# All three gates of a graph GRU by seven products of quarters, with another order of products, copies and low parts

## The chip, the cores and the metric

The kernel runs on one NeuronCore of a Trainium2 chip. In this kernel TensorE (PE) multiplies matrices into banks of PSUM, VectorE (DVE) and ScalarE (ACT) work on banks and on tiles in SBUF, GpSimd (POOL) on tiles in SBUF, and SyncE (SP) issues the DMAs. Each engine has its own list of instructions, and waits for the others by semaphores. The metric is the device time of one execution in microseconds, as the median of three runs.

## What is computed

32 graphs of 512 nodes with 256 features are normalised, passed through ReLU and then through three layers of a gated graph network:

```python
A = (adj != 0).astype(x.dtype)
h = relu(layernorm(x))
for i in range(3):
    m = einsum('bnd,de->bne', h, weight[i])
    aggr = einsum('bst,bsd->btd', A, m)
    gi = aggr @ w_ih.T + b_ih
    gh = h @ w_hh.T + b_hh
    r = sigmoid(i_r + h_r)
    z = sigmoid(i_z + h_z)
    n = tanh(i_n + r * h_n)
    h = (1 - z) * n + z * h
return x + h
```

## The kernel before

The three weight products `weight[i] @ w_ih.T` are made once at the start (`wx`), so a layer aggregates the state itself and multiplies the aggregate (`agg`) and the state (`h`) by 256x256 blocks of `wx` and `wh`, one per gate. Every f32 operand is split into a high and a low f16 part, and a product is three matmuls: high by high, high by low, low by high. ScalarE makes the high parts, VectorE the low part of the aggregate, GpSimd all other low parts.

An item is one layer of one graph. Graphs are worked on in pairs; a pair p has six items q = 0 to 5, layer q // 2 of graph m = q % 2, so that the end of one graph's item (gates, new state, its transposes by DMA) lies beside the other graph's item on TensorE. There are 16 pairs, 96 items. The first pair has its own code at the start; pairs 1 to 14 are a loop on VectorE, ScalarE and GpSimd and are written out on TensorE and SyncE.

State and aggregate lie transposed: 128 partitions by two feature halves (d) by 512 nodes. The products of gates r and z are not done as four quarter products each but as a scheme of seven, in which sums of weight quarters (`form_*`, `s3_*`) meet sums of halves of the data (`t_sb` with `t_hi`, `t_lo`, made by `t1_sum` L742, `t32_sum` L748 and L751, `t4_sum` L757). The seven products are collected in the banks `a_ps`, `b_ps` and `p_ps`; ScalarE copies one (`copy_m1` L574) into `b_ps`, another to SBUF (`copy_m5` L579), and VectorE adds that where it is needed (`shared_sum` L818, L823). A quarter product of all halves is `block_product` (L1049 to L1053), 12 matmuls of 256 columns, of which an item has 84. The candidate n is not in the scheme: `candidate` (L1032 to L1034) makes `hn_ps` and `in_ps` in 24 matmuls of 512 columns. The aggregation is 16 matmuls of 512 columns (L1074, L1076).

The order of work is written by hand, as the function `item` of each engine. VectorE, in the item after, weighs the new state: `weigh` (L782 difference to the old state, L787 times z) and `renew` (L795). ScalarE then makes its high part (`state_hi` L540), GpSimd its low part (`state_lo` L429), and SyncE transposes both back to node order (`turn_h` L331), before the graph's next aggregation.

For a graph's first layer the state comes from the normalisation: GpSimd makes its low part (`ln_lo` L459), SyncE turns both parts (`turn_h0`), and GpSimd adds the turned parts to the f32 state (`sum_h0` L423, in item 0 for graph 1 of the pair and in item 5 for graph 0 of the next), on which VectorE's first difference of the coming item waits (`t1_sum` L742). Two more things are done on the side: the mask of the next pair (`make_mask` L716, items 4 and 5) and the output sum of the last pair (`fin_sum` L465 on GpSimd, `add_out` L725 on VectorE, items 1 and 2).

## Time and profile before

| | us |
|---|---|
| runs (three) | 1754.31, 1754.87, 1754.95 |
| median | 1754.87 |
| the profiled execution, its own time | 1754.06 |
| its span, first to last instruction | 1752.2 |
| granted clock of TensorE, mean | 0.997 |

The profile is of one execution. Busy shares are of the span; a matmul's shown time includes its way through the array, so that the distance of two starts, and not the shown time, is what one costs in a row. A wait is shown as idle time ahead of an instruction with the engine that released it.

### The profile page before, as it was taken

What the parts mean: (1) busy time and instruction counts of PE and PEld (TensorE: products, weight loads), DVE (VectorE), ACT (ScalarE), POOL (GpSimd) and SP (SyncE); (2) the same over time, 40 slices, a digit from 0 to 9 for tenths busy, and PEclk for the clock granted to TensorE, in tenths of its full rate; (3) what the DMA queues carried; (4) which work ended last, traced back from release to release, by engine and by line L of the source; (5) the groups of instructions that cost most, each with busy time, mean ns of one, the idle gap of its engine ahead of it and who ended that gap; (6) DMA issues with size and microseconds to landing.
All of it is one profiled execution on the core that took longest, in us unless ns stands there. A gap on an engine that the chain in (4) does not pass through costs nothing.

```text
span 1752.2 us, 31907 instructions
## 1 busy us (share of the span) xinstructions
PE 1734.8 (99%) x12007; PEld 1179.9 (67%) x12007; DVE 1416.5 (81%) x1922; ACT 1162.6 (66%) x2012; POOL 1066.3 (61%) x626
## 2 busy tenths in 40 slices
PE   8999999999999999999999999999999999999998
PEld 5667666666666666766666666666676666666665
DVE  6887878788787888888878788787878788788776
ACT  6676666766667676675766667666676666757665
POOL 4667475665656656566474665757566566565644
PEclk9999999999999999999999999999999999999999
DMA  5434243443523333333333343434343343333231
GB/s 156 103 73 109 73 80 102 82 99 79 114 65 87 90 98 96 89 68 104 90 96 86 67 114 76 106 73 89 93 85 97 85 108 72 86 91 74 44 83 48
DMA packets 337851, 154.53 MB, mean 88 GB/s; under 512 B 270672, under 2 KB 321104, under 8 KB 337744
## 3 DMA queue, kind: packets, MB, share of 16 engines
q1 hardware_dynamic: 337744, 152.88, 36.6%
q8 instruction: 95, 1.56, 0.4%
q14 instruction: 12, 0.10, 0.0%
HBM read 69.47 MB, written 16.78 MB: 49 GB/s over the span
## 4 chain that ended last, share of the span: by engine, by line
PE 97%; DVE 1%; DMA 1%; POOL 1%; SPq 0%; issue 0%; ACT 0%; DVEq 0%
PE agg_ps L1076 9%; PE agg_ps L1074 9%; PE b_ps L1049 7%; PE b_ps L1053 7%; PE b_ps L1051 7%; PE p_ps L1049 5%; PE p_ps L1053 5%; PE p_ps L1051 5%; PE a_ps L1049 5%; PE a_ps L1053 5%; PE hn_ps L1032 5%; PE a_ps L1051 5%; PE hn_ps L1033 5%; PE hn_ps L1034 5%; PE in_ps L1032 2%; PE in_ps L1033 2%
## 5 line engine op out<-in xcount | busy, mean ns | idle before, releaser
L441 POOL TENSOR_TENSOR t_lo<-t_sb,t_hi 128x512 f16<-128x512 f32 x288 | 438.8, 1538 | 297.4 <-ACT t_hi L550 297.3
L435 POOL TENSOR_TENSOR t_lo<-t_sb,t_hi 128x512 f16<-128x512 f32 x96 | 153.7, 1601 | 334.5 <-ACT t_hi L545 334.5
L1074 PE MATMUL agg_ps<-mask,nat_hi 128*128 128x512 f16 x768 | 291.2, 379 | 0.0
L1076 PE MATMUL agg_ps<-mask,nat_lo 128*128 128x512 f16 x768 | 291.1, 379 | 0.0
L429 POOL TENSOR_TENSOR hT_lo<-hT,hT_hi 128x1024 f16<-128x1024 f32 x95 | 226.1, 2380 | 15.2 <-ACT hT_hi L540 7.8
L823 DVE TENSOR_TENSOR stage<-b_ps,stage 128x512 f32<-128x512 f32 x96 | 66.3, 691 | 200.7 <-PE b_ps L1053 200.7
L550 ACT ACTIVATE t_hi<-t_sb 128x512 f16<-128x512 f32 x288 | 169.2, 619 | 86.5 <-DVE t_sb L751 86.5
L593 ACT ACTIVATE n_sb<-n_sb,bih_sb,gate_unscale 128x512 f32<-128x512 f32 x192 | 145.8, 806 | 78.9 <-DVE n_sb L776 78.9
L787 DVE TENSOR_TENSOR r_sb<-z_sb,r_sb 128x1024 f32<-128x1024 f32 x95 | 166.4, 1751 | 32.0 <-ACT z_sb L561 31.9
L540 ACT ACTIVATE hT_hi<-hT 128x1024 f16<-128x1024 f32 x95 | 100.4, 1057 | 124.2 <-DVE hT L795 124.2
L795 DVE SCALAR_TENSOR_TENSOR hT<-n_sb,r_sb 128x1024 f32<-128x1024 f32 x95 | 177.1, 1864 | 0.0
L561 ACT ACTIVATE z_sb<-stage,bsum,gate_unscale 128x256 f32<-128x256 f32 x192 | 104.9, 593 | 86.2 <-DVE stage L823 86.1
L555 ACT ACTIVATE r_sb<-a_ps,bsum,gate_unscale 128x256 f32<-128x256 f32 x192 | 97.1, 556 | 94.1 <-PE a_ps L1053 94.1
L1032 PE MATMUL hn_ps<-hT_hi,wh_hi 128*128 128x512 f16 x384 | 146.3, 381 | 0.0
L1033 PE MATMUL hn_ps<-hT_lo,wh_hi 128*128 128x512 f16 x384 | 146.2, 381 | 0.0
L1034 PE MATMUL hn_ps<-hT_hi,wh_lo 128*128 128x512 f16 x384 | 146.1, 380 | 0.0
L769 DVE SCALAR_TENSOR_TENSOR n_sb<-hn_ps,bhn,r_sb 128x512 f32<-128x512 f32 x192 | 134.4, 741 | 0.1
L782 DVE SCALAR_TENSOR_TENSOR r_sb<-n_sb,hT 128x1024 f32<-128x1024 f32 x95 | 116.3, 1224 | 21.8 <-ACT n_sb L593 20.1
L1076 PEld LDWEIGHTS agg_ps<-mask,nat_lo 128*128 128x128 f16 x768 | 75.1, 98 | 80.6 <-issue 0.2
L1074 PEld LDWEIGHTS agg_ps<-mask,nat_hi 128*128 128x128 f16 x768 | 75.1, 98 | 80.5
L762 DVE SCALAR_TENSOR_TENSOR agg_lo<-agg_ps,agg_hi 128x512 f16<-128x512 f32 x192 | 122.9, 681 | 0.0
L818 DVE TENSOR_TENSOR p_ps<-b_ps,stage 128x512 f32<-128x512 f32 x96 | 67.1, 699 | 55.9 <-PE b_ps L1053 55.5
(153 smaller groups left out, 5186.6 us busy)
## 6 DMA issues: line engine op xcount, KB each, us to landing
adj_in<-adj SPq DMA_DIRECT2D x32, 1024.0 KB, 7.6
x_in<-x SPq DMA_DIRECT2D x32, 512.0 KB, 4.0
x_out<-x SPq DMA_DIRECT2D x32, 512.0 KB, 4.9
out<-x_out SPq DMA_DIRECT2D x31, 512.0 KB, 3.1
nat_hi<-hT_hi SPq DMA_TRANSPOSE x64, 3.1
nat_lo<-hT_lo SPq DMA_TRANSPOSE x64, 3.1
stage<-w_t SPq DMA_DIRECT2D x3, 256.0 KB, 5.7
stage<-wih_t SPq DMA_DIRECT2D x2, 384.0 KB, 4.0
```

What stands on the lines that cost most here:

```text
L429: pool.tensor_tensor(hT_lo[m][(l + 1) % 2][:, :, :], hT[m][:, :, :], hT_hi[m][(l + 1) % 2][:, :, :], ALU.subtract).then_inc(h_lo_ready, 1)
L441: pool.tensor_tensor(t_lo[:, k, :, :], t_sb[:, k, :, :], t_hi[:, k, :, :], ALU.subtract).then_inc(t_lo_ready, 1)
L550: act.activation(t_hi[:, k, :, :], t_sb[:, k, :, :], ACT.Copy).then_inc(t_hi_ready, 1)
L795: dve.scalar_tensor_tensor(out=hT[m][:, :, :], in0=n_sb[:, :, :], scalar=H_SCALE, in1=dif_sb[:, :, :], op0=ALU.mult, op1=ALU.subtract).the ...
L1032: pe.matmul(dst, w_hi[:, d, :], x_hi[:, d, :], start=d == 0, stop=False)
L1033: pe.matmul(dst, w_hi[:, d, :], x_lo[:, d, :], start=False, stop=False)
L1034: last = pe.matmul(dst, w_lo[:, d, :], x_hi[:, d, :], start=False, stop=d == DC - 1)
L1049: pe.matmul(dst[:, c, :], w_hi[:, d, cols], x_hi[:, d, :], start=start and c == 0 and d == 0, stop=False, skip_group_check=True)
L1051: pe.matmul(dst[:, c, :], w_hi[:, d, cols], x_lo[:, d, :], start=False, stop=False, skip_group_check=True)
L1053: last = pe.matmul(dst[:, c, :], w_lo[:, d, cols], x_hi[:, d, :], start=False, stop=d == DC - 1, skip_group_check=True)
L1074: pe.matmul(agg_ps[:, j, :], nat_hi[m][:, j, c, :], mask[m][:, c, :], start=c == 0, stop=False)
L1076: mm = pe.matmul(agg_ps[:, j, :], nat_lo[m][:, j, c, :], mask[m][:, c, :], start=False, stop=c == SC - 1)
```

## The change

The candidate joins r and z: each of the seven quarter products now takes all three gates, split by state and aggregate. The seven products have quarters of the 256x256 blocks as weights (`A11`, `A12`, `A22` and the sums `S1` to `S4`, 128x128 each, for three gates), and four sums each of data quarters: `th_sb` of the state, `ta_sb` of the aggregate, 256 columns. r and z of one product are made together (`rz`, 6 matmuls), the candidate's two parts apart (`cand_h` and `cand_a`, 3 each), all of 256 columns. Each has its own banks: `a_ps`, `b_ps`, `p_ps` for r and z, `an_ps`, `bn_ps`, `pn_ps` for the candidate, and so copies and sums of its own (`copy_m1n`, `copy_m5n`, `shared_sum_n`, `corner_sum_n`). Gates, candidate steps and tanh of a quarter are at the end of an item and at the front of the next one. The f32 state of the first layer has a place of its own (`h0T`, in `prod_sb`). The weight sums are made for all gates in the first pair.

Cut to its core (the items of the four engines and what they call there):

```diff
-            def block_product(dst, w_hi, w_lo, x_hi, x_lo, start=False):
-                for c in range(DC):
-                    cols = slice(c * P, (c + 1) * P)
-                    for d in range(DC):
...
+            def weigh_block(dst, slots, gates, w_hi, w_lo, x_hi, x_lo, start=False):
+                for s, g in zip(slots, gates):
+                    pe.matmul(dst[:, s, :], w_hi[:, g, :], x_hi, start=start and s == slots[0], stop=False,
+                              skip_group_check=True)
+                    pe.matmul(dst[:, s, :], w_hi[:, g, :], x_lo, start=False, stop=False, skip_group_check=True)
+                    last = pe.matmul(dst[:, s, :], w_lo[:, g, :], x_hi, start=False, stop=True, skip_group_check=True)
+                return last
...
+                    rz(a_ps, wh_hi, wh_lo, A11, *h11, begin=True)
+                    rz(p_ps, wh_hi, wh_lo, S1, *th[T1], begin=True)
+                    pe.wait_ge(agg_lo_ready, halves(p, q, 0))
+                    rz(a_ps, wxh, wxl, A11, *a11).then_inc(m1_ready, 1)
+                    pe.wait_ge(pre_ready[0][0], items(*ended))
+                    cand_h(an_ps, A11, *h11, begin=True)
+                    pe.wait_ge(pre_ready[0][1], items(*ended))
+                    cand_h(pn_ps, S1, *th[T1], begin=True)
+                    cand_a(an_ps, A11, *a11).then_inc(m1n_ready, 1)
+                    rz(p_ps, wxh, wxl, S1, *ta[T1]).then_inc(m5_ready, 1)
+                    cand_a(pn_ps, S1, *ta[T1]).then_inc(m5n_ready, 1)
+                    pe.wait_ge(m1_copied, items(p, q))
...
+                pe.wait_ge(m1n_copied, items(p, q))
+                cand_h(bn_ps, S2, *th[T2])
...
+                pe.wait_ge(u4_ready, items(p, q))
+                pe.wait_ge(ta_lo_ready[T3], items(p, q))
+                rz(b_ps, wh_hi, wh_lo, S3, *th[T3])
+                rz(b_ps, wxh, wxl, S3, *ta[T3]).then_inc(u3_ready, 1)
+                pe.wait_ge(u4n_ready, items(p, q))
+                cand_h(bn_ps, S3, *th[T3])
+                cand_a(bn_ps, S3, *ta[T3]).then_inc(u3n_ready, 1)
...
             def item(p, q, first, last):
                 l, m = q // 2, q % 2
-                t_low(p, q, 1)
-                t_low(p, q, 2)
-                state_lo(*before(p, q))
-                t_low(p, q, 3)
...
-                if q == 0:
-                    sum_h0(p, 1)
-                if q == ITEMS - 1 and not last:
-                    sum_h0(p + 1, 0)
+                th24_low(p, q)
+                ta_low(p, q, T1)
+                ta_low(p, q, T2)
+                ta_low(p, q, T3)
+                if q == 0:
+                    sum_h0(p, 1)
+                if q == ITEMS - 1 and not last:
+                    sum_h0(p + 1, 0)
+                state_lo(*before(p, q))
+                ta_low(p, q, T4)
+                if q < ITEMS - 1 or not last:
+                    th13_low(*following(p, q))
+                if q < 2 and not first:
+                    fin_sum(p - 1, m)
+                if l == LAYERS - 1 and not last:
+                    ln_lo(p + 1, m)
...
+                ta1_sum(p, q)
+                gate_n(*ended, 1, 0, bn_ps)
+                pre_n(*ended, 1, 0, bn_ps)
+                low_agg(p, q, 0)
+                ta2_sum(p, q)
+                ta3_sum(p, q)
+                low_agg(p, q, 1)
+                ta4_sum(p, q)
+                weigh(*ended, first)
+                renew(*ended, first)
+                shared_sum(p, q)
+                if q < ITEMS - 1 or not last:
+                    dve.wait_ge(th13_lo_ready, items(p, q))
+                    th13_sum(*coming, early)
+                shared_sum_n(p, q)
+                gate_n(p, q, 0, 0, an_ps)
+                pre_n(p, q, 0, 0, an_ps)
+                if offset:
+                    ln_offset(p + 1, (q - 1) // 3 if not first else (q - 2) // 2)
+                corner_sum(p, q)
+                corner_sum_n(p, q)
...
+                if q in (1, 2) and not first:
+                    add_half(q - 1, 0)
+                pre_n(p, q, 1, 1, c22n_sb)
...
+                gate_n(p, q, 0, 1, pn_ps)
+                pre_n(p, q, 0, 1, pn_ps)
...
+                if l == LAYERS - 1 and not last:
+                    make_mask(m)
+                if q in (1, 2) and not first:
+                    add_half(q - 1, 1)
...
+                r_gate(b_ps, 1, 0)
+                agg_high_first(p, q)
+                th24_high(p, q)
+                ta_high(p, q, T1)
+                agg_high_second(p, q)
+                tanh(1)
+                z_gate(b_ps, 1, 0)
+                copy_m1(p, q)
+                ta_high(p, q, T2)
+                copy_m5(p, q)
+                copy_m1n(p, q)
+                copy_m5n(p, q)
+                ta_high(p, q, T4)
+                ta_high(p, q, T3)
+                state_hi(*ended, first)
+                r_gate(a_ps, 0, 0)
+                z_gate(a_ps, 0, 0)
```

How the change moves instructions shows at two places, both in the loop over pairs, in the first item of a pair. GpSimd before, from the state's low part (L429) to the low part of the coming item's first difference (L435); L423 is the sum of the first state:

```order
L429 TENSOR_TENSOR hT_lo_1<-hT,hT_hi_1 128x1024 [waits h_hi_ready]
L440 REGISTER_ALU
L441 TENSOR_TENSOR t_lo<-t_sb,t_hi 128x512 [waits t_hi_ready]
L414 ISA
L415 TENSOR_TENSOR ln_rstd<-ln_ve,minus_half 128x4 [waits ln_eps_added]
L464 REGISTER_ALU
L465 TENSOR_TENSOR ln_y<-fin_hi,fin_lo 128x1024 [waits fin_turned0]
L422 ISA [waits h_lo_ready]
L423 TENSOR_TENSOR hT<-hT_hi_0,hT_lo_0 128x1024 [waits turned1]
L435 TENSOR_TENSOR t_lo<-t_sb,t_hi 128x512 [waits t1_hi_ready]
```

GpSimd now, from the third agg low part (`ta_hi_ready1` is T3) to the output sum; L470 is the sum of the first state, L476 the state's low part:

```order
L482 TENSOR_TENSOR ta_lo<-ta_sb,ta_hi 128x256 [waits ta_hi_ready1]
L468 ISA
L469 ISA [waits h_new]
L470 TENSOR_TENSOR prod_sb<-hT_hi_0,hT_lo_0 128x1024 [waits turned1]
L475 REGISTER_ALU
L476 TENSOR_TENSOR hT_lo_1<-hT,hT_hi_1 128x1024 [waits h_hi_ready]
L482 TENSOR_TENSOR ta_lo<-ta_sb,ta_hi 128x256 [waits ta_hi_ready3]
L488 TENSOR_TENSOR th_lo<-th_sb,th_hi 128x512 [waits th13_hi_ready]
L523 REGISTER_ALU
L524 TENSOR_TENSOR ln_y<-fin_hi,fin_lo 128x1024 [waits fin_turned0]
```

The sum has moved from behind the output sum to ahead of the state's low part and behind the third agg low part. VectorE before, from the second bank sum (L823) to the end of the item; L742 is the difference that waits for the first state's sum:

```order
L823 TENSOR_TENSOR stage<-b_ps,stage 128x512 [waits u3_ready]
L768 REGISTER_ALU [waits r2_sig,r1_sig]
L769 SCALAR_TENSOR_TENSOR n_sb<-hn_ps,bhn,r_sb 128x512 [waits hn_ready] x2
L776 TENSOR_TENSOR n_sb<-in_ps,n_sb 128x512 [waits gated,in_ready]
L776 TENSOR_TENSOR n_sb<-agg_ps,n_sb 128x512 [waits gated,in_ready]
L706 TENSOR_SCALAR ln_rs<-ln_rstd 128x4 [waits ln_rstd_ready]
L712 SCALAR_TENSOR_TENSOR ln_nb<-ln_mv,ln_rs 128x4 [waits ln_rs_ready]
L741 ISA [waits t1_lo_ready]
L742 TENSOR_TENSOR t_sb<-hT 128x512 [waits h0_summed]
L782 SCALAR_TENSOR_TENSOR r_sb<-n_sb,hT 128x1024 [waits n_tanh]
L787 TENSOR_TENSOR r_sb<-z_sb,r_sb 128x1024 [waits dif_ready,z1_sig,z2_sig]
```

VectorE now, from the state's update (L988) to the two corner sums; L906 is the difference that waits for the first state's sum, L1010 and L1016 are the bank sums of r and z and of the candidate:

```order
L988 SCALAR_TENSOR_TENSOR hT<-n_sb,r_sb 128x1024 [waits h_lo_ready]
L1010 TENSOR_TENSOR p_ps<-b_ps,stage 128x512 [waits m5_copied,u2_ready]
L902 ISA [waits th13_lo_ready]
L906 TENSOR_TENSOR th_sb<-prod_sb 128x512 [waits h0_summed]
L1016 TENSOR_TENSOR pn_ps<-bn_ps,stage 128x512 [waits m5n_copied,u2n_ready]
L957 SCALAR_TENSOR_TENSOR n_sb<-an_ps,bhn,r_sb 128x256 [waits r_sig00,n11_ready]
L963 TENSOR_TENSOR n_sb<-an_ps,n_sb 128x256 [waits gated00]
L1021 TENSOR_TENSOR stage<-b_ps,stage 128x512 [waits u3_ready]
L1026 TENSOR_TENSOR c22n_sb<-bn_ps,stage 128x512 [waits u3n_ready]
```

The difference has moved from behind all that the item's gates need to between the two bank sums.

## Rows read from the trace of the kernel before

**Rows 1.** The page: busy time by engine; the chain's shares by engine.

```profile
PE 1734.8 (99%) x12007; PEld 1179.9 (67%) x12007; DVE 1416.5 (81%) x1922; ACT 1162.6 (66%) x2012; POOL 1066.3 (61%) x626
...
PE 97%; DVE 1%; DMA 1%; POOL 1%; SPq 0%; issue 0%; ACT 0%; DVEq 0%
```

**Rows 2.** TensorE in order of time: start us, us, line, operation, shapes, count.

```profile
903.40 0.27 PE L1049 MATMUL b_ps<-t_hi,wx_hi 128*128 128x256 f16 x1
...
904.71 0.38 PE L1074 MATMUL agg_ps<-mask,nat_hi 128*128 128x512 f16 x1
...
908.17 0.27 PE L1049 MATMUL a_ps<-hT_hi,wh_hi 128*128 128x256 f16 x1
...
922.52 0.38 PE L1074 MATMUL agg_ps<-mask,nat_hi 128*128 128x512 f16 x1
```

**Rows 3.** ScalarE in order of time, at the start and in an item.

```profile
24.05 0.47 ACT L658 ACTIVATE prod_sb<-p_ps 128x384 f32<-128x384 f32 x1
...
922.75 1.52 ACT L593 ACTIVATE n_sb<-n_sb,bih_sb,gate_unscale 128x512 f32<-128x512 f32 x2 [0.82 <-DVE n_sb L776]
...
924.69 1.00 ACT L561 ACTIVATE z_sb<-b_ps,bsum,gate_unscale 128x256 f32<-128x256 f32 x2
...
928.98 1.15 ACT L550 ACTIVATE t_hi<-t_sb 128x512 f16<-128x512 f32 x2 [0.86 <-DVE t_sb L751]
930.09 0.60 ACT L579 ACTIVATE stage<-p_ps 128x512 f32<-128x512 f32 x1
931.97 1.06 ACT L540 ACTIVATE hT_hi<-hT 128x1024 f16<-128x1024 f32 x1 [1.28 <-DVE hT L795]
```

**Rows 4.** VectorE in order of time, around the start of a pair.

```profile
1098.75 1.40 DVE L769 SCALAR_TENSOR_TENSOR n_sb<-hn_ps,bhn,r_sb 128x512 f32<-128x512 f32 x2
1100.07 0.68 DVE L776 TENSOR_TENSOR n_sb<-in_ps,n_sb 128x512 f32<-128x512 f32 x1
...
1101.65 0.69 DVE L742 TENSOR_TENSOR t_sb<-hT 128x512 f32<-128x512 f32 x1 [0.30 <-POOL hT L423]
1102.34 1.23 DVE L782 SCALAR_TENSOR_TENSOR r_sb<-n_sb,hT 128x1024 f32<-128x1024 f32 x1
...
1106.90 1.28 DVE L762 SCALAR_TENSOR_TENSOR agg_lo<-agg_ps,agg_hi 128x512 f16<-128x512 f32 x2
1108.10 1.86 DVE L795 SCALAR_TENSOR_TENSOR hT<-n_sb,r_sb 128x1024 f32<-128x1024 f32 x1
```

**Rows 5.** GpSimd in order of time, same stretch.

```profile
1099.41 2.14 POOL L423 TENSOR_TENSOR hT<-hT_hi,hT_lo 128x1024 f32<-128x1024 f16 x1
...
1107.72 3.26 POOL L441 TENSOR_TENSOR t_lo<-t_sb,t_hi 128x512 f16<-128x512 f32 x2 [3.15 <-ACT t_hi L550]
...
1113.21 1.16 POOL L441 TENSOR_TENSOR t_lo<-t_sb,t_hi 128x512 f16<-128x512 f32 x1
...
1115.32 2.13 POOL L465 TENSOR_TENSOR ln_y<-fin_hi,fin_lo 128x1024 f32<-128x1024 f16 x1
1117.40 2.13 POOL L423 TENSOR_TENSOR hT<-hT_hi,hT_lo 128x1024 f32<-128x1024 f16 x1
```

**Rows 6.** GpSimd and VectorE in order of time, at the kernel's start.

```profile
24.32 1.15 POOL L447 TENSOR_TENSOR form_lo<-stage,form_hi 128x512 f16<-128x512 f32 x1
24.38 1.12 DVE L706 TENSOR_SCALAR ln_rs<-ln_rstd 128x4 f32<-128x4 f32 x1
...
25.44 2.12 POOL L423 TENSOR_TENSOR hT<-hT_hi,hT_lo 128x1024 f32<-128x1024 f16 x1
...
25.54 2.04 DVE L712 SCALAR_TENSOR_TENSOR ln_nb<-ln_mv,ln_rs 128x4 f32<-128x4 f32 x1
```

**Rows 7.** The mask on VectorE and the state's low part on GpSimd, in order of time.

```profile
1181.70 1.58 DVE L716 TENSOR_SCALAR mask<-adj_in 128x2048 f16<-128x2048 int32 x1
...
1182.34 2.92 POOL L429 TENSOR_TENSOR hT_lo<-hT,hT_hi 128x1024 f16<-128x1024 f32 x1
```

**Rows 8.** The page's DMA issues: the transposes of the state's low part, us to landing.

```profile
nat_lo<-hT_lo SPq DMA_TRANSPOSE x64, 3.1
```

909 lines of the change are left out of this document (537 added, 372 removed).

## The prediction

> **What bounds the kernel now.** I read the page first, then the order of time on each engine through one item in the middle (one graph and one layer; 96 items, 6 in a pair of graphs). The page shows TensorE busy 99% of the span and 97% of the chain that ended last, VectorE 81%, ScalarE 66%, GpSimd 61% [rows 1]. In the order of time a block of 12 matmuls of 256 columns takes 1.31 us (0.109 each), the 16 of 512 columns of the aggregation 3.46 us (0.216 each), and the next item's aggregation starts 17.81 us after this one's [rows 2]. That is the sum of its matmuls: 40 x 0.216 + 84 x 0.109 = 17.8. So TensorE never waits, and every wait that the change puts on it costs in full.
>
> The profiled execution took 1754.06 us (span 1752.2 and 1.86 around it), 0.8 below the median of the three runs, 1754.87; the sum is made against 1754.06. A measurement of this kernel tells about 0.2% (3.5 us) from no change.
>
> **Part 1: matmuls.** The 24 candidate products of 512 columns become 42 of 256; the r and z products stay 84. An item is then 16 x 0.216 + 126 x 0.109 = 17.2 us, 0.6 less: -58 us over 96 items. Both sizes run in the kernel before, so the prices are known [rows 2].
>
> Rows first: two short matmuls take 0.218 us, one long 0.216, so halving costs next to nothing. The page "TensorE: Matmul & The Clock Gate" of the Trainium skill, section "Back-to-back issue gap", gives 81 ns for 128 columns and 131 ns for 512 in streams of loads and matmuls. An estimate between them is 98 ns for 256; by it an item would rise from 13.5 to 14.4 us and the term would be +93 instead of -58. The 17.81 us of the item speak against it.
>
> **Part 2: work beside TensorE.** Per item ScalarE gets two more bank copies (0.60 each), and four 256-column copies instead of two of 512 (0.37 each, between the 0.47 of 384 columns and nothing) [rows 3]: about +1.7 on 12.1 (1162.6 / 96). VectorE gets two more sums of 512 from banks (0.60 spaced) while other pieces are halved at 0.33 to 0.50 instead of 0.60 to 0.70 [rows 4]: +0.6 to +1.9 on 14.75 (1416.5 / 96). GpSimd keeps its total to 0.5. None reaches 17.2, so as totals they cost nothing; what counts is where they stand. The bank copies reach TensorE with 0.3 us to spare (the copy of the first candidate bank ends 8.4 us into the item, its product is due at 8.7); without that cover, at most 0.3 per item. The state's low part ends at 13.6 and its transpose lands 3.1 us later [rows 8], 16.7 against 17.2; without that cover up to 0.4 in four items of a pair, 0 to 24 us in all. I take 0 for both and keep these ends in the range.
>
> **Part 3: the sum of the first state (main term).** In items 0 and 5 of a pair GpSimd's sum of the turned first state moves from the end of its item to behind the third agg low part, and VectorE's difference that waits for it moves from the end of its item to between the two bank sums that TensorE waits for. All times from the item's start on TensorE:
> - The last m5 bank is done after 36 short products, 3.46 + 36 x 0.109 = 7.4, seen by ScalarE 0.2 later. ScalarE copies three banks from 7.3 on, spaced 0.5, then two 256-column copies (0.3): the third high part ends at 9.45 [rows 3].
> - GpSimd can take its low part at 9.5, unless VectorE is in the state's update. That has two operands in SBUF, and such instructions and GpSimd's wait for each other: the update took 1.86 instead of 1.23 when it began 0.38 us behind a GpSimd instruction, and the two of GpSimd 3.26 instead of 2 x 1.16 [rows 4, 5]. The update ends between 9.7 and 10.1, from the aggregation's first half (1.9), two short copies (2.6), the last candidate quarter (3.9), tanh (5.0), and three 1024-column instructions at 1.23 [rows 3, 4]. I take 10.1 for the low part's start; the ends are 9.5 and 10.2.
> - The low part of 256 columns: 0.6 (between the 1.16 of 512 columns and 0.3). The sum: 2.13, next start after 2.08 [rows 5]. So the sum ends at 12.8.
> - Behind it on GpSimd stands the state's low part (2.13), whose high part is ready at 11.2. GpSimd's next instruction starts 0.05 us before the last one's end [rows 5], VectorE's 0.10 behind it (1101.55 to 1101.65, [rows 4, 5]). At the start of the kernel VectorE lost twice when it came 0.06 and 0.10 behind: 1.12 us for an instruction of four columns, and 2.04 for another, each until GpSimd's end [rows 6]. So the difference waits for the state's low part too, until 14.9, then takes 0.6.
> - The candidate's bank sum follows (0.68): 16.2. Its product on TensorE is due after 84 short ones, 3.46 + 84 x 0.109 = 12.6. TensorE stands 3.6 us.
> There are 15 such items 0 and 15 such items 5 (the first pair's item 0 and the last pair's item 5 have none): 30 x 3.6 = **+108**. With the low part at 9.5 it is 30 x 3.0 = 90.
>
> **Part 4: the front of items 2 and 5.** TensorE needs the first agg low part 4.8 us into the item. Ahead of it lie ScalarE's first tanh (0.76), a gate (0.5), two short copies (0.7) and on VectorE a difference, two candidate steps and the low part (1.6) [rows 3, 4]. So the last candidate quarter of the item before must be done by 1.2, and VectorE free by 3.1. In a plain item they are (-0.6). In item 1 the two halves of the output sum stand around that quarter; the first is ready when GpSimd's next low part (1.16) starts and the second behind GpSimd's output sum (2.13) [rows 5]: the quarter ends at 2.4, item 2 stands 1.2. In item 4 ScalarE's centring waits for the offset, and the mask comes when GpSimd's 2.13 us low part has begun. The mask and GpSimd's instructions exclude each other as well: 2.92 instead of 2.13 behind it [rows 7]. VectorE is free at 3.6 to 4.9, so item 5 stands 0.5 to 1.8; I take 1.1. 15 x (1.2 + 1.1) = **+34**; ends 0 and 45.
>
> **Part 5: start and end.** Eight weight sums with their high and low parts are new ahead of and in the first item, and a gate and a candidate step behind the last product. A GpSimd low part of 512 columns takes 1.15 there [rows 6]; of the eight most lie beside matmuls. I take **+5**, ends 0 and 12.
>
> Sum: 1754.1 - 58 + 108 + 34 + 5 = **1843 us**. With low ends (90, 0, 0) it is 1786, with high ends and 24 for transposes 1893.
>
> **The rivals.**
> - *VectorE gets in ahead of the state's low part.* Then the difference runs at 12.9 and the bank sum ends at 14.1: 1.5 per stand, 30 x 2.1 less, 1780. For it speaks only that no such pair of instructions runs in the steady part; against it the two rows of the start [rows 6].
> - *Faster: the sum is hidden.* If the bank sum is out by 12.6, both waits of part 3 are nothing. Then the first state's sum has to start by 9.2, the third agg low part by 8.6, and so ScalarE has to be through its three bank copies by 7.9. It decides there: the copies would have to be spaced 0.2 instead of 0.5 [rows 3], or TensorE's own order would give that bank earlier than my count. Without part 3 it is 1735 us, without part 4 as well 1701. For it speaks that TensorE's work does shrink, and that my stands hang on a chain of five steps on three engines.
> - *The long products are cheaper than I count,* so cutting them loses. From rows this is excluded to 1%, since 40 x 0.216 + 84 x 0.109 gives the measured item. By the page named in part 1 the time would be 1994.
> - *VectorE becomes the bound everywhere.* 14.75 + 1.9 = 16.7, and blocked instructions on top may bring it over 17.2 in items 1 and 2; over 1876 in all.
> - That the change doesn't do what it says: the order of instructions has 18 more matmuls in each item, as counted, so I give it nothing.
>
> **How the numbers follow.** The forecast has 0.56 (of part 4 from 0 to 45, 1786 to 1876), VectorE first 0.15 (1746 to 1790), the hidden sum 0.24 (1697 to 1760), the bound elsewhere 0.04, the page's spacing 0.01. Of the hidden sum 0.20 lies under -0.2% (below 1751) and 0.04 within 0.2%; all else is slower. So faster 0.20, same 0.04, slower 0.76. A range from 1742 to 1876 leaves out some 0.15 of the hidden sum and 0.05 above; those slower alone lie from 1760 to 1876.
>
> **What would show it.** In the changed profile TensorE's busy share falls to some 92%, and its chain gets DVE and POOL steps. Right: items 1 to 4 of a pair at 17.2 (item 2 at 18.4), items 0 and 5 near 20.8 and 21.9; idle time of TensorE ahead of the product on the candidate's bank sum, ended by VectorE; VectorE's difference of the first state ending right behind the state's low part on GpSimd, its time far over 0.69. Wrong: all items equal at 17.2, or a difference of 0.69 right behind the sum, or idle time elsewhere, at the gates or the transposes, above all. A page in which items 0 and 5 stand less than 1 us sinks the forecast.

## The result and the profile after

The changed kernel takes 1892.39 us (median of four runs, 1890.14 to 1901.06) against 1754.78 for the kernel before in the same session: 1.079 times as long (95% interval 1.076 to 1.083), +137.6 us. The prediction was 1843 with a range up to 1876; the result lies 16 us above the range. The profiled execution took 1892.14 us.

The page's busy line, TensorE's clock by slices and the chain that ended last, where [rows 1] had TensorE at 99% and 97% of the chain:

```profile
PE 1716.7 (91%) x13739; PEld 1357.5 (72%) x13739; DVE 1633.4 (86%) x2801; ACT 1275.0 (67%) x2502; POOL 1044.8 (55%) x818
...
PEclk8899999999999999999989999999999999999999
...
PE 46%; DVE 21%; issue 15%; ACT 9%; POOL 8%; DMA 2%; SPq 0%; DVEq 0%; POOLq 0%; ACTq 0%
```

TensorE's waits after, first in the first pair (22.8 to 166.7 us), then in pairs 1 to 15 (166.7 to 1860). The columns: the waiting tile and line, the releaser; us in total, times, the longest:

```profile
PE a_ps L1294 <- DVE agg_lo L950: 22.4, 5, 10.2
PE bn_ps L1294 <- DVE pn_ps L1016: 5.3, 3, 3.4
...
PE bn_ps L1294 <- DVE pn_ps L1016: 96.1, 29, 3.4
PE a_ps L1294 <- DVE agg_lo L950: 28.5, 27, 1.4
PE agg_ps L1341 <- DMA nat_lo<-hT_lo: 5.7, 6, 1.2
```

The second part is what parts 3 and 4 of the prediction named, the candidate's bank sum and the first agg low part; the first pair's waits are in no part of it.

Below, a stand is a stretch in which TensorE waits. Measured from one start of an aggregation to the next, an item is 17.2 us where nothing waits. The pair that begins at 624.26 us has 20.67, 17.2, 18.2, 17.21, 17.21 and 22.37 us, together 112.86 (before: 106.8); six others of the pairs 1 to 14 take 112.7 to 112.9, and such a one is called a plain pair. Item 0 of that pair, in the order of time on TensorE, VectorE and GpSimd:

```profile
640.33 0.28 PE L1294 MATMUL bn_ps<-th_hi,wh_hi 128*128 128x256 f16 x1 [3.28 <-DVE pn_ps L1016]
...
634.34 0.69 DVE L1010 TENSOR_TENSOR p_ps<-b_ps,stage 128x512 f32<-128x512 f32 x1
637.07 2.59 DVE L906 TENSOR_TENSOR th_sb<-prod_sb 128x512 f32<-128x512 f32 x1 [2.04 <-POOL prod_sb L470]
639.59 0.69 DVE L1016 TENSOR_TENSOR pn_ps<-bn_ps,stage 128x512 f32<-128x512 f32 x1
...
633.80 1.15 POOL L482 TENSOR_TENSOR ta_lo<-ta_sb,ta_hi 128x256 f16<-128x256 f32 x1 [1.80 <-ACT ta_hi L611]
634.92 2.12 POOL L470 TENSOR_TENSOR prod_sb<-hT_hi,hT_lo 128x1024 f32<-128x1024 f16 x1
636.99 2.13 POOL L476 TENSOR_TENSOR hT_lo<-hT,hT_hi 128x1024 f16<-128x1024 f32 x1
```

VectorE's difference (L906) is let go by the sum at 637.07, 0.08 us behind the start of the state's low part (L476), and shows 2.59 us instead of 0.69: it ends at 639.66, past the end of the low part at 639.12. Only then comes the bank sum, and TensorE's product behind a wait of 3.28 us. (Such an item grows by some 0.2 us more than the wait shown, here from 17.2 to 20.67, as the shown time of the last product runs into the stand.)

At the front of item 5 the mask (before: [rows 7]) stands behind the low part of the coming graph, 3.02 us (1.22 in runs 12 and 15, where that low part waits for it), and the first agg product waits 1.41:

```profile
603.64 3.02 DVE L873 TENSOR_SCALAR mask<-adj_in 128x2048 f16<-128x2048 int32 x1
...
603.45 2.12 POOL L518 TENSOR_TENSOR nat_lo<-ln_y,nat_hi 128x1024 f16<-128x1024 f32 x1
...
608.23 0.28 PE L1294 MATMUL a_ps<-agg_hi,wx_hi 128*128 128x256 f16 x1 [1.41 <-DVE agg_lo L950]
```

Two things in the profile go beyond the sum: one had no term, the other a far smaller one. The first is the clock. In some pairs the products behind the 3.3 us stand run at half speed. The lines show the item 0 that begins at 968.35: ahead of the stand, the stand, behind it, and back at full speed; below them the stand at 636.9 and what follows it. A line has the stretch and its length, the busy time of PE, PEld, DVE, ACT and POOL with the number of instructions, then the granted clock, the DMA's share and GB/s:

```profile
968.35:981.00 12.65, 12.65 (x102) 9.68 (x99) 9.00 (x13) 8.93 (x19) 6.10 (x7) 1.00 0.20 38
981.00:984.30 3.30, 0.14 (x2) 0.00 (x0) 3.25 (x3) 0.00 (x0) 3.17 (x3) 0.83 0.33 62
984.30:990.10 5.80, 5.79 (x28) 4.12 (x29) 5.65 (x12) 2.64 (x5) 2.68 (x2) 0.51 0.97 272
990.10:991.70 1.60, 1.60 (x17) 1.43 (x16) 1.43 (x8) 0.46 (x1) 0.73 (x1) 1.00 1.05 408
...
636.90:640.30 3.40, 0.15 (x2) 0.00 (x0) 3.23 (x3) 0.00 (x0) 3.29 (x3) 1.00 0.36 68
640.30:644.90 4.60, 4.57 (x42) 4.11 (x43) 4.57 (x12) 2.52 (x5) 1.46 (x2) 1.00 0.95 232
```

After the stand at 981 the granted clock is 0.51, the lower of its two levels, for 5.8 us, and a product of 256 columns costs 0.21 us; after the same stand at 636.9 it stays at 1.00 and one costs 0.11. That item 0 takes 23.32 us, not 20.67. Read product by product over the whole trace, those at 0.21 us instead of 0.11 cost 28 us: 20 behind the stands of items 0 and 5 in the pairs 1 to 15, and 8 in the first pair (before: 1.7, all in the first pair). The page "TensorE: Matmul & The Clock Gate" of the Trainium skill, section "Wait — 56ns, not 53.3ns?", gives columns / 1.2 GHz at the lower level and columns / 2.4 GHz + 2.5 ns at the upper; for 256 columns that is 213 and 109 ns, and both agree with the rows.

The second is the first pair, of which part 5 took 5 us for start and end together: 143.87 us against 116.50 before. Its first item takes 34.2 us (before 23.4). From its rows, TensorE, then VectorE, then GpSimd:

```profile
38.40 0.40 PE L1294 MATMUL a_ps<-agg_hi,wx_hi 128*128 128x256 f16 x1 [10.23 <-DVE agg_lo L950]
51.53 0.37 PE L1294 MATMUL p_ps<-hT_hi,wh_hi 128*128 128x256 f16 x1 [2.80 <-POOL wx_lo L500]
...
32.29 1.38 DVE L906 TENSOR_TENSOR th_sb<-hT 128x512 f32<-128x512 f32 x1 [4.74 <-POOL hT L470]
34.51 1.12 DVE L863 TENSOR_SCALAR ln_rs<-ln_rstd 128x4 f32<-128x4 f32 x1
36.66 1.01 DVE L1141 TENSOR_TENSOR wx_lo<-prod_sb,wx_hi 128x384 f16<-128x384 f32 x2
...
30.15 2.11 POOL L470 TENSOR_TENSOR hT<-hT_hi,hT_lo 128x1024 f32<-128x1024 f16 x1
...
46.21 2.14 POOL L518 TENSOR_TENSOR nat_lo<-ln_y,nat_hi 128x1024 f16<-128x1024 f32 x1 [0.21 <-ACT nat_hi L599]
...
50.16 1.22 POOL L500 TENSOR_TENSOR wx_lo<-stage,wx_hi 128x384 f16<-128x384 f32 x1
```

The first agg low part (ending at 38.3) stands in VectorE's order behind the differences of the state, which wait for a sum that GpSimd makes behind two weight parts, and behind the offset and the weights' low parts; the fourth weight sum's low part on GpSimd comes behind the coming graph's low part and lets the fourth product block go at 51.5. Of the 27 us that the pair is longer, 6 are products at half speed (7.7 us against 1.7 before), behind these stands and in items 1, 2 and 4.

Where the 138.1 us between the two profiled executions lie: up to the first aggregation +0.1; first pair +27.4; pairs 1 to 14 +105.8 (1601.3 against 1495.5, a mean of 114.38 a pair against 106.82); the first five items of the last pair +3.1; the end +1.6.

### The profile page after: what moved, and what is told of

It is laid out like the page before. It is cut to its first block, busy times and chain, and to the rows that moved or that the text cites. A ratio compares the mean times of both kernels' runs of the same rounds, so it can differ in the third digit from the quotient of the medians.

```text
span 1890.3 us, 37304 instructions
## 1 busy us (share of the span) xinstructions
PE 1716.7 (91%) x13739; PEld 1357.5 (72%) x13739; DVE 1633.4 (86%) x2801; ACT 1275.0 (67%) x2502; POOL 1044.8 (55%) x818
## 4 chain that ended last, share of the span: by engine, by line
PE 46%; DVE 21%; issue 15%; ACT 9%; POOL 8%; DMA 2%; SPq 0%; DVEq 0%; POOLq 0%; ACTq 0%
PE agg_ps L1341 5%; PE agg_ps L1343 5%; POOL prod_sb L470 3%; POOL ta_lo L482 3%; DVE n_sb L957 3%; PE b_ps L1294 3%; PE b_ps L1297 3%; PE b_ps L1296 3%; DVE n_sb L963 3%; PE p_ps L1294 3%; PE p_ps L1296 3%; PE p_ps L1297 3%; PE a_ps L1294 2%; PE a_ps L1297 2%; PE a_ps L1296 2%
## 5 line engine op out<-in xcount | busy, mean ns | idle before, releaser
L482 POOL TENSOR_TENSOR ta_lo<-ta_sb,ta_hi 128x256 f16<-128x256 f32 x384 | 356.4, 928 | 320.6 <-ACT ta_hi L611 320.6
L488 POOL TENSOR_TENSOR th_lo<-th_sb,th_hi 128x512 f16<-128x512 f32 x96 | 128.7, 1341 | 241.6 <-ACT th_hi L616 241.6
L635 ACT ACTIVATE n_sb<-n_sb,bih_sb,gate_unscale 128x512 f32<-128x512 f32 (+1 forms) x193 | 156.0, 809 | 143.4 <-DVE n_sb L963 143.4
L476 POOL TENSOR_TENSOR hT_lo<-hT,hT_hi 128x1024 f16<-128x1024 f32 x95 | 202.8, 2135 | 41.5 <-ACT hT_hi L606 41.5
L494 POOL TENSOR_TENSOR th_lo<-th_sb,th_hi 128x512 f16<-128x512 f32 x96 | 115.6, 1204 | 162.4 <-ACT th_hi L621 162.4
L611 ACT ACTIVATE ta_hi<-ta_sb 128x256 f16<-128x256 f32 x384 | 148.3, 414 | 18.9 <-DVE ta_sb L923 18.1
L1294 PE MATMUL b_ps<-th_hi,wh_hi 128*128 128x256 f16 x576 | 158.1, 275 | 0.0
L1296 PE MATMUL b_ps<-th_lo,wh_hi 128*128 128x256 f16 x576 | 157.8, 274 | 0.0
L1297 PE MATMUL b_ps<-th_hi,wh_lo 128*128 128x256 f16 x576 | 157.6, 274 | 0.0
L1296 PE MATMUL b_ps<-ta_lo,wx_hi 128*128 128x256 f16 x576 | 157.0, 273 | 0.0
L1294 PE MATMUL b_ps<-ta_hi,wx_hi 128*128 128x256 f16 x576 | 157.0, 273 | 0.0
L1297 PE MATMUL b_ps<-ta_hi,wx_lo 128*128 128x256 f16 x576 | 157.0, 273 | 0.0
L978 DVE TENSOR_TENSOR r_sb<-z_sb,r_sb 128x1024 f32<-128x1024 f32 x95 | 140.3, 1477 | 12.6
```

The lines of the kernel that those rows point to most:

```text
L476: pool.tensor_tensor(hT_lo[m][(l + 1) % 2][:, :, :], hT[m][:, :, :], hT_hi[m][(l + 1) % 2][:, :, :], ALU.subtract).then_inc(h_lo_ready, 1)
L482: pool.tensor_tensor(ta_lo[:, k, :], ta_sb[:, k, :], ta_hi[:, k, :], ALU.subtract).then_inc(ta_lo_ready[k], 1)
L488: pool.tensor_tensor(th_lo[:, 0:2, :], th_sb[:, 0:2, :], th_hi[:, 0:2, :], ALU.subtract).then_inc(th13_lo_ready, 1)
L494: pool.tensor_tensor(th_lo[:, 2:4, :], th_sb[:, 2:4, :], th_hi[:, 2:4, :], ALU.subtract).then_inc(th24_lo_ready, 1)
L611: act.activation(ta_hi[:, k, :], ta_sb[:, k, :], ACT.Copy).then_inc(ta_hi_ready[k], 1)
L635: act.activation(n_sb[:, j, part], pre_sb[:, j, part], ACT.Tanh, bias=bih_sb[:, 2 * DC + j:2 * DC + j + 1], scale=gate_unscale[:, 0:1]).th ...
```

## The experiments

Every run was compared with runs of the kernel before in its own session (1754.3 to 1755.3); where gains are given, they are against 1892.4 of the changed kernel, from another session. Runs 1 to 3 each change one thing of it.

**Run 1: the difference later.** Does the stand go if VectorE makes the difference behind the two corner sums?

```diff
                 shared_sum(p, q)
-                if q < ITEMS - 1 or not last:
+                if (q < ITEMS - 1 or not last) and q not in (0, ITEMS - 1):
                     dve.wait_ge(th13_lo_ready, items(p, q))
                     th13_sum(*coming, early)
                 shared_sum_n(p, q)
...
                 corner_sum_n(p, q)
+                if (q < ITEMS - 1 or not last) and q in (0, ITEMS - 1):
+                    dve.wait_ge(th13_lo_ready, items(p, q))
+                    th13_sum(*coming, early)
```

> The edit: in items 0 and 5 of a pair VectorE makes its difference of the coming first state (th13_sum) behind the second corner sum, not between the two bank sums that TensorE waits for. Theory A (the difference holds the candidate's bank sum, and nothing else is late there): TensorE's idle time of 3.3 to 3.6 us ahead of the candidate product in items 0 and 5 is gone, item 0 takes 17.2 to 17.5 us instead of 20.7 and item 5 some 18.8 instead of 22.4; 30 x 3.4 = 102 us less, and with TensorE's clock back at its full level up to 25 more: 1765 to 1790 us. Rival B (the difference only moves the stand: its product, the low part or the following item becomes late instead): the idle time reappears at the next item's second product block, less than 40 us gained, 1850 to 1892. Rival C (the sum itself is what GpSimd is late with, the third low part too): idle ahead of the b_ps block, 1820 to 1860.

Measured: 1889.05 us (1881.11 to 1893.23). TensorE's waits:

```profile
PE a_ps L1297 <- DVE agg_lo L950: 117.8, 59, 10.2
PE b_ps L1297 <- POOL ta_lo L482: 25.6, 30, 0.9
```

The waits for the candidate's bank sum are down to 2.2 us in all, but the first agg low part of the next item is late instead: up to 3.1 us in item 1 and 1.7 in item 0 outside the first pair; rival C's sign, a wait ahead of the b_ps block, is there too, at 0.9. The total and the place are rival B's. The difference's place held the bank sum, but moving it only moved the loss: at the end of an item 0 (here at 634.7 to 640.7 us) VectorE now meets GpSimd step after step, and the difference, a gate and the third difference take 1.55, 1.44 and 2.34 us instead of 0.69, 0.47 and 0.41 (the rows of run 9 show the same).

**Run 2: the low part waits for the difference.**

```diff
+                if q in (0, ITEMS - 1) and not (last and q == ITEMS - 1):
+                    pool.wait_ge(th13_ready, items(*following(p, q)))
                 state_lo(*before(p, q))
```

> The edit: in items 0 and 5 GpSimd starts the state's low part only when VectorE's difference is done, so that the two can't meet; everything else stands as in the changed kernel. Theory A (of the 3.4 us, about 2.0 is the difference held off by the state's low part that GpSimd starts ahead of it): the difference takes 0.7 us right behind the sum instead of 2.5, TensorE's wait falls from 3.4 to 1.3 to 1.5 us, 30 x 2.0 = 60 us less and some of the 25 of the clock: 1805 to 1835 us. Rival B (the difference waits for the sum alone and its long duration is only a matter of how it is recorded): the wait stays at 3.3 to 3.5, 1888 to 1896. Rival C (the state's low part, 0.7 us later, is late for its transposes): gain under 40, new idle time ahead of the aggregation.

Measured: 1830.67 us (1830.57 to 1830.82), 61.7 less. VectorE and GpSimd in an item 0:

```profile
618.81 0.69 DVE L908 TENSOR_TENSOR th_sb<-prod_sb 128x512 f32<-128x512 f32 x1 [2.03 <-POOL prod_sb L470]
619.41 0.69 DVE L1018 TENSOR_TENSOR pn_ps<-bn_ps,stage 128x512 f32<-128x512 f32 x1
...
616.66 2.12 POOL L470 TENSOR_TENSOR prod_sb<-hT_hi,hT_lo 128x1024 f32<-128x1024 f16 x1
619.66 2.13 POOL L476 TENSOR_TENSOR hT_lo<-hT,hT_hi 128x1024 f16<-128x1024 f32 x1 [0.89 <-DVE th_sb L908]
```

Theory A: the difference takes 0.69 instead of 2.59 and TensorE waits 1.3 instead of 3.3 (in item 5: 1.6 instead of 3.4). So 2 us of each stand are VectorE held off by the low part, and the rest is the sum, whose end at 618.8 lies too late for two VectorE steps. In a plain pair item 0 goes from 20.67 to 18.65 and item 5 from 22.37 to 20.54, while item 1 rises from 17.2 to 18.3: 2.7 a pair, 40 us in 15. The other 20 or so are the clock, 0.991 instead of 0.979, with no half-speed stretch behind the shorter stands of pairs 1 to 15. The page "SBUF — State Buffer" of the Trainium skill, section "SBUF: two separate sides", says of a VectorE instruction with two operands in SBUF and a GpSimd instruction that reads there that the one that starts first holds the shared ports for its whole length and the other blocks; the two durations of the difference agree with it.

**Run 3: TensorE kept busy through the stand.**

```diff
+                if q in (0, ITEMS - 1) and not start and not (last and q == ITEMS - 1):
+                    for _ in range(18):
+                        pe.matmul(agg_ps[:, 0, 0:G * P], ident_h[:, :],
+                                  wh_hi[:, 0, :, :].rearrange("p g i -> p (g i)"), start=True, stop=True,
+                                  skip_group_check=True)
                 pe.wait_ge(u4n_ready, items(p, q))
```

> The edit adds 18 products of 384 columns (about 2.9 us) into the aggregation's bank, which is read out by then, on TensorE just ahead of the wait for the candidate's bank sum in items 0 and 5; nobody reads them. Theory A (TensorE's clock falls to its lower level because it stands there 3.3 to 3.6 us): the bank sum comes no earlier, so items 0 and 5 keep the 3.4 us, but the stretches at 0.21 us per 256 columns behind the stand are gone, the granted clock rises from 0.979 to over 0.99 and the time falls by 15 to 25 us: 1865 to 1878. Rival B (the clock falls for another reason, the work of the whole chip or the time since the start): stretches stay, 1888 to 1900. If the added products delay what follows, each item by under 0.3 us, the time rises by up to 9 from either.

Measured: 1870.53 us (1870.41 to 1872.95), 21.9 less, by adding work. The same pair's item 0 as above, ahead of the added products, with them, and behind:

```profile
955.25:968.40 13.15, 13.15 (x106) 10.11 (x104) 10.83 (x14) 9.64 (x19) 8.36 (x7) 1.00 0.22 43
968.40:971.40 3.00, 2.64 (x17) 1.41 (x16) 3.00 (x3) 0.00 (x0) 2.78 (x2) 1.00 0.24 44
971.40:975.90 4.50, 4.50 (x42) 4.03 (x43) 4.47 (x12) 2.52 (x5) 1.47 (x2) 1.00 0.94 227
```

Theory A: the bank sum comes no earlier, items 0 and 5 keep 20.67 and 22.4 us in all the steady pairs, and the half-speed stretches behind them are gone (clock 0.992). So the 20 us of slow products there hang on TensorE's standing still: with the stands filled the items are as long and their products fast. Not all of the 21.9 us is theirs: the first pair is 3.2 us shorter too, mainly in its item 1, where nothing is added and the clock shows 1.00 instead of 0.92.

**Runs 4 and 6: the fronts of items 2 and 5.** The offset of graph 0 moves from item 1 to item 3, ScalarE's centring from items 3 and 4 to items 4 and 5; run 6 also moves SyncE's input loads:

```diff
-                offset = q in (2 if first else 1, 4) and not last
+                offset = q in (3, 4) and not last
...
                 if l == LAYERS - 1 and not last:
+                    ln_center(p + 1, m)
                     ln_hi(p + 1, m)
-                if q in (3, 4) and not last:
-                    ln_center(p + 1, q - 3)
```

Run 6 as well, on SyncE:

```diff
                     turn_h(p, 2 + m)
-                    if p + 2 < PAIRS:
-                        load_x(p + 2, m)
                 if not last:
                     turn_h0(p + 1, 0)
+                if p + 2 < PAIRS:
+                    load_x(p + 2, 0)
                 turn_fin(p, 0)
+                if p + 2 < PAIRS:
+                    load_x(p + 2, 1)
```

> The edit: the offset of the coming pair's first graph is made in item 3 instead of item 1, and ScalarE's centring of each graph in items 4 and 5 (just ahead of its high part) instead of 3 and 4, so that ScalarE doesn't wait for the offset in item 4. Theory A (the fronts of items 2 and 5 stand because of that offset and of ScalarE's wait for it): item 2 goes from 18.2 to 17.2 to 17.5, item 5 from 22.4 to 20.7 to 21.2, 15 x (0.8 + 1.4) = 33 us less: 1855 to 1865. Rival B (the mask and the halves of the output sum are what holds them): under 12 us, 1880 to 1895. Rival C (3.1 us of centring and high part don't fit ScalarE's idle time in item 5): item 0's front stands instead, no gain.

Run 4 measured 2121.92 us, 230 more. No theory had it. The waits of TensorE and of SyncE's queue:

```profile
PE bn_ps L1293 <- DVE pn_ps L1015: 226.3, 30, 12.7
PE agg_ps L1340 <- DMA nat_lo<-hT_lo: 67.3, 19, 5.9
...
SPq L356 <- ACT ln_y L593: 502.8, 28, 23.0
```

SyncE's load of the input (L356) waits for the centring, and the transposes of the states stand behind it in SyncE's queue: the first state is turned late, and TensorE stands up to 12.7 (the sum of the first state, L470, waits some 9.4 us for its transposes there). All the same, item 2 fell to 17.2.

> The edit is that of the run with the later centring, with SyncE's loads of the input two pairs ahead put behind the turning of the coming first state, instead of behind the turning of items 2 and 3. Theory A (the 12.7 us stand in item 5 and the late aggregation came from SyncE, which waited for the centring with the transposes queued behind it): both are gone, item 2 is at 17.2, item 5 at 21 to 21.9 (its candidate stand of 3.4 stays, its front falls under 1.2), 1850 to 1875 us against 2122. Rival B (ScalarE's later high part itself delays the first state): item 5 keeps 5 us and more over 17.2 + 3.4 + 1.6, over 1900 us.

Run 6 measured 1900.65 us (1895.99 to 1902.98). The 12.7 us are gone and SyncE no longer waits for the centring ahead of the transposes; TensorE's waits came as expected (item 2 17.2; item 5's front 0.7 instead of 1.4; item 4 gained a front of 0.3), but the time did not, and neither theory has it: the total is rival B's, its late first state in item 5 is not there. The clock fell to 0.963, with half-speed stretches behind the 3.4 us stands in more of the pairs than before (items 0 over 21.5 us in 9 of the pairs 1 to 14, against 4). Slow products cost 53 us in this run against 28: what the fronts gave, the clock took.

Item 2 tells what held it. In the changed kernel the two steps of the offset stand in item 1 between the first candidate quarter and the corner sums, and a half of the output sum (L886), which runs beside GpSimd's, takes 1.76 us behind them:

```profile
657.83 0.80 DVE L863 TENSOR_SCALAR ln_rs<-ln_rstd 128x4 f32<-128x4 f32 x1
658.67 0.59 DVE L869 SCALAR_TENSOR_TENSOR ln_nb<-ln_mv,ln_rs 128x4 f32<-128x4 f32 x1
...
664.19 1.76 DVE L886 SCALAR_TENSOR_TENSOR x_out<-ln_y,x_out 128x512 f32<-128x512 f32 x1
```

In run 6 that half still shows 1.76 us, and item 2 doesn't stand: the 1.4 us of the offset were enough to make its stand.

**Run 5: the sum's path mended.** The difference behind the first candidate quarter, the fourth agg low part ahead of the state's low part, and that only behind the second candidate quarter:

```diff
-                if q < ITEMS - 1 or not last:
+                if (q < ITEMS - 1 or not last) and q not in (0, ITEMS - 1):
...
                 pre_n(p, q, 0, 0, an_ps)
+                if (q < ITEMS - 1 or not last) and q in (0, ITEMS - 1):
+                    dve.wait_ge(th13_lo_ready, items(p, q))
+                    th13_sum(*coming, early)
```

On GpSimd:

```diff
-                state_lo(*before(p, q))
-                ta_low(p, q, T4)
+                if q in (0, ITEMS - 1) and not (last and q == ITEMS - 1):
+                    ta_low(p, q, T4)
+                    pool.wait_ge(pre_ready[1][1], items(p, q))
+                    state_lo(*before(p, q))
+                else:
+                    state_lo(*before(p, q))
+                    ta_low(p, q, T4)
```

> The edit, in items 0 and 5 only: VectorE makes the difference of the coming first state behind the first candidate quarter (so behind both bank sums), and GpSimd takes the fourth agg low part right behind the sum and starts the state's low part only when VectorE's second candidate quarter is done, so that the difference, the second one and the gate step don't meet it. The state's low part of those items feeds only the output, so nothing on TensorE waits for it. Theory A (what made the stand, and what moved it to the front of the next item when only the difference was put later, is VectorE being held off by GpSimd): no stand ahead of the candidate product, none at the fourth low part, item 0 at 17.2 to 17.6, the front of item 1 under 1.2, item 5 at 18.8 to 19.2 (its front of 1.6 stays): 1770 to 1800 us. Rival B (VectorE's own work of these items, 17 us and more with statistics and mask, is the bound, whatever GpSimd does): fronts of items 0 and 1 stand 2 us and more, 1820 to 1880.

Measured: 1819.16 us (1818.17 to 1822.88), 73 less, not the 92 to 122 of theory A, and 1 us short of rival B's range. The waits for the bank sum are gone; the longest list is now

```profile
PE p_ps L1302 <- POOL ta_lo L482: 52.3, 29, 2.1
```

GpSimd itself comes too late to the next item's first low part: the state's low part stood back so far that its queue runs over the item's end. Items 0 and 1 stand for it 2.1 and 1.6 us, about what rival B has, but from GpSimd's side and not from VectorE's sum of work. A plain pair is 109.3 us.

**Run 9: the low part as soon as the difference is done.** As run 5, with one wait changed:

```diff
-                    pool.wait_ge(pre_ready[1][1], items(p, q))
+                    pool.wait_ge(th13_ready, items(*following(p, q)))
```

> As the run with the sum's path mended (difference behind the first candidate quarter, fourth agg low part right behind the sum), but GpSimd's state low part waits only for the difference, not for the second candidate quarter. Theory A (in that run GpSimd itself came late to the first agg low part of the next item, 2.1 and 1.6 us of TensorE, because the state's low part stood back too far): those two waits fall under 0.5 us each, no wait ahead of the candidate product, fronts of items 0 and 1 under 1.0; a pair at 106 to 108 instead of 109.3: 1770 to 1800 us. Rival B (VectorE's second difference and gate step now meet the state's low part again and the fronts stand 2 us): 1815 to 1850.

Measured: 1914.60 us (1911.51 to 1915.36): rival B by its sign, though far above its 1815 to 1850; slow products cost 47 us of it, against 28 in the changed kernel. VectorE and GpSimd at the end of an item 0 (the second difference, a gate, the third difference; the state's low part, the next low part, the output sum):

```profile
642.66 0.68 DVE L1026 TENSOR_TENSOR stage<-b_ps,stage 128x512 f32<-128x512 f32 x1
643.26 0.68 DVE L1031 TENSOR_TENSOR c22n_sb<-bn_ps,stage 128x512 f32<-128x512 f32 x1
643.86 1.46 DVE L917 TENSOR_TENSOR th_sb<-prod_sb,th_sb 128x256 f32<-128x256 f32 x1
645.24 1.37 DVE L962 SCALAR_TENSOR_TENSOR n_sb<-c22n_sb,bhn,r_sb 128x256 f32<-128x256 f32 x1
646.53 2.34 DVE L923 TENSOR_TENSOR th_sb<-prod_sb,th_sb 128x256 f32<-128x256 f32 x1
...
642.90 2.14 POOL L476 TENSOR_TENSOR hT_lo<-hT,hT_hi 128x1024 f16<-128x1024 f32 x1 [0.71 <-DVE th_sb L911]
645.06 1.27 POOL L488 TENSOR_TENSOR th_lo<-th_sb,th_hi 128x512 f16<-128x512 f32 x1
646.29 2.30 POOL L524 TENSOR_TENSOR ln_y<-fin_hi,fin_lo 128x1024 f32<-128x1024 f16 x1
```

Three VectorE steps of 0.41 to 0.47 us take 5.2 together, as each ends just behind a GpSimd instruction; the next GpSimd instruction is then ahead of the next step. The two corner sums with one operand in a bank run at their 0.68 beside the same low part. TensorE then stands 4.4 us at the front of item 1, and 2.8 at that of item 0.

**Runs 7, 10, 13 and 14: the first pair.** Run 7 takes GpSimd's sum ahead of the weight parts, and the agg low part and the raw weights' low parts ahead of the differences; run 10 also takes the parts of weight sums 3 and 4 ahead of the coming graph's centring and low part:

```diff
             formh_low(0)
-            rstd(0, 1)
+            sum_h0(0, 0, True)
             form_low(0)
             formh_low(1)
-            sum_h0(0, 0, True)
+            th13_low(0, 0)
             form_low(1)
-            th13_low(0, 0)
```

On VectorE:

```diff
+            raw_low_top(0)
...
+            ta1_sum(0, 0)
+            low_agg(0, 0, 0)
             th13_sum(0, 0, True)
```

Run 10 as well, on GpSimd:

```diff
                 formh_low(2)
                 form_low(2)
-                ta_low(0, 0, T3)
-                ln_lo(0, 1)
                 formh_low(3)
                 form_low(3)
+                ta_low(0, 0, T3)
...
                 ta_low(0, 0, T4)
+                ln_lo(0, 1)
```

> The edit is in the first pair alone: GpSimd sums the first state ahead of two low parts of weights and the second graph's rstd; VectorE takes the low parts of the raw weights, the first agg sum and the first agg low part ahead of the differences of the state, and the offset of the second graph behind the fourth agg sum; ScalarE copies the first agg half ahead of the state's high part, and scales and splits the second layer's weights in item 1 rather than ahead of its agg copies. Theory A (TensorE's 10.2 us ahead of the first agg product and the long items 0 and 2 of the first pair come from these steps standing ahead of the first agg low part): the wait falls to 1 to 3 us, the first pair from 143.9 us to 126 to 134, 1875 to 1884 us in all (less where TensorE's clock comes up sooner). Rival B (the first item is bound by the eight weight sums and their low parts, the wait only moves): the first pair stays over 139, 1888 us and more.

> The first pair alone. Beside the earlier start edit, the bias sums stand ahead of the weight low parts on VectorE, the second graph's statistics behind the weight sums 3 and 4, and ScalarE and GpSimd take the parts of weight sums 3 and 4 ahead of the second graph's centring, high and low part. Theory A (the first item is bound by the chain of weight sums and the parts that GpSimd takes of them, since the fourth product block waited for the fourth weight sum's low part until 51.2 to 51.5 us in both runs): the first item falls from 34.2 us to 24 to 28, the first pair from 143.9 to 128 to 136: 1875 to 1884 us, with the clock's stretches in the steady part as they come. Rival B (TensorE's clock, at half in the first 15 us of the item, sets it): the first item stays over 31.

Run 7 also has the scaling and splitting of the second layer's weights on ScalarE in item 1. It measured 1894.09 us (1889.48 to 1900.04); the first wait is 4.2 instead of 10.2 us, but the fourth block still starts at 51.2, and the pair takes 141.3. Run 10: 1892.62 (1891.33 to 1896.78); the first item falls to 27.6, as expected, but the second rises to 24.6 (4.1 us of it a wait for GpSimd's low part behind the second graph's sum, which now comes late): 140.3. Run 7 came out as its rival B has it (over 139, over 1888). In run 10 theory A has the first item and misses the pair and the total, and rival B misses the item.

> The kernel of the run with added products, with 56 more of them (about 9 us) in the first item, ahead of the wait for the first agg low part, which is 10.2 us; nobody reads them. It is compared with 1870.5 us of that run. Theory A (the first item's 34 us are TensorE's products at the lower clock, brought on by the 10.2 us stand): that wait's end stays at 38.4 us, but the clock stays up behind it, the first item falls from 34.5 to 28 to 31 us, 1864 to 1868. Rival B (the first item is bound by the eight weight sums and their parts on the other engines, the clock costs nothing there): the first item stays at 34 to 35 us, 1869 to 1873, and the fourth product block still waits for the last weight part until about 51.5 us.

```diff
+                    for _ in range(56):
+                        pe.matmul(prod_ps[5][:, 0:G * P], ident_h[:, :],
+                                  wh_hi[:, 0, :, :].rearrange("p g i -> p (g i)"), start=True, stop=True,
+                                  skip_group_check=True)
                     pe.wait_ge(agg_lo_ready, 1)
```

Run 13: 1872.72 us (1869.69 to 1872.82), against 1870.53 of run 3: rival B. The stretches of its first item, and its fourth block:

```profile
30.00:38.00 8.00, 7.90 (x49) 4.54 (x47) 4.96 (x7) 1.69 (x4) 6.08 (x5) 1.00 0.00 0
38.00:46.00 8.00, 6.95 (x63) 6.09 (x63) 5.39 (x13) 6.82 (x15) 3.40 (x5) 1.00 0.01 3
...
52.07 0.37 PE L1294 MATMUL p_ps<-hT_hi,wh_hi 128*128 128x256 f16 x1 [3.47 <-POOL wx_lo L500]
```

With the clock at 1.00 (the changed kernel has 0.55 and 0.81 there), the item is no shorter: 35.3 us, and the fourth block waits until 52.1. Up to that block the first item is bound by the weight sums and their parts on the other three engines. Behind it products run at half speed in both kernels, so this run doesn't tell what the clock costs there.

> The second reorder of the start (first item 27.6 us) with the added products in items 0 and 5, so that the steady part has no clock losses; compared with 1870.5 us. Theory A (the first pair's length is a chain of weight work that moves from item to item): the first pair at 138 to 141 us, the time 1866 to 1871, that is under 4 us gained, with the item after the first longer by most of what the first one gained. Rival B (the clock losses of the steady part hid the gain): 1858 to 1864.

Run 14 has the edits of runs 10 and 3: 1869.35 us (1868.29 to 1869.69), first pair 140.1. Theory A: the reorder is worth 1 us, no more than two runs differ by, so the steady part's clock hid no gain. The rest of the first pair is not taken apart: items 2 and 4 of it (some 23 us each) begin with a late agg low part in all runs, a wait of 3 to 5 us; that it stands behind the second and third layers' weight sums is read from the order and not tried.

**Runs 8, 11, 12 and 15: everything together.** Run 8 joins runs 5, 6 and 7. Run 11 joins runs 9, 6 and 10, with both offsets just ahead of the state's update, and GpSimd's low part of the coming graph behind its mask. Run 12 is run 11 with the output sums, the output halves and graph 0's statistics an item later. Run 15 is run 12 with the ends of items 0 and 5 taken apart. The lines of run 15 on GpSimd, beside run 12's:

```diff
                 if q in (0, ITEMS - 1) and not (last and q == ITEMS - 1):
+                    pool.wait_ge(th2_ready, items(*following(p, q)))
                     ta_low(p, q, T4)
-                    pool.wait_ge(th13_ready, items(*following(p, q)))
+                    if q == 0:
+                        pool.wait_ge(pre_ready[1][1], items(p, q))
+                    else:
+                        pool.wait_ge(th4_ready, items(*following(p, q)))
                     state_lo(*before(p, q))
```

> The edits of the three runs beside it together: the first state's sum without a meeting on the shared access, the later offset and centring with SyncE's loads moved, and the start. Theory A (the three losses are separate): item 0 17.2 to 17.6, item 2 17.2, item 5 17.2 to 18.4, a pair 103.2 to 106 instead of 114.4, first pair 126 to 134: 1715 to 1755 us, so no slower than the kernel before (1754.6). Rival B (VectorE's sum of work is the bound, and what is gained at one place is lost at the next): a pair at 108 and more, over 1780 us.

> The two runs beside it together, with the fronts: the offsets of both graphs made just ahead of the state's update in items 3 and 4, the centring in items 4 and 5 with SyncE's loads behind the turning of the first state, and GpSimd's low part of the coming graph only behind its mask. Theory A (each loss is removed at its place, and what stays is TensorE's 17.2 us an item): a pair at 103.2 to 105, first pair 120 to 130: 1710 to 1740 us, faster than the kernel before by 1 to 2.5%. Rival B (VectorE's and GpSimd's sum of work with their exclusions bounds an item at 18 and more): 1760 us and over, slower than the kernel before.

> As the run with everything together, with item 0's end relieved: GpSimd's two output sums go from items 0 and 1 to items 1 and 2, VectorE's halves of the output from items 1 and 2 to 2 and 3, the statistics of the coming pair's first graph from item 0 to item 1, and SyncE's stores behind the turning of the second state. Theory A (in that run VectorE lost three times in item 0's end, to the state's low part, the low part behind it and the output sum, 1.46 + 1.38 + 2.34 us for steps of 0.41 to 0.47, and so item 1's front stood 4.4 us): with the output sum gone from there, item 1's front stands under 1.0 us, its 25.2 us become 17.2 to 18.2, a pair 104 to 106: 1728 to 1755 us, level with the kernel before or up to 1.5% faster. Rival B (VectorE's sum of work in items 1 to 3 is too much with the steps moved there): items 2 to 4 stand 1 us and more each, over 1765 us.

> As the last run of everything together, with the ends of items 0 and 5 taken apart: VectorE makes both differences of the coming first state that stand there at once, GpSimd takes the fourth agg low part only behind them, and the state's low part in item 0 behind the second candidate quarter, in item 5 behind the third difference. Theory A (what is left at the fronts of items 0 and 1 is VectorE held off by GpSimd): these fronts fall from 0.8 and 1.2 us to 0.5 or less, a pair from 106.5 to 104.5 to 105.5, 1755 to 1772 us against 1784.5. Rival B (VectorE's sum of work): no change over 0.5 us a pair, 1778 to 1790. Rival C (the corner sum comes later by the second difference and TensorE waits for it): item 0 or 5 over 18.5.

| run | us | against before (95%) | pairs 1 to 14 | first pair |
|---|---|---|---|---|
| 8 | 1842.77 | 1.051 (1.049 to 1.052) | 110 to 113 | 133.9 |
| 11 | 1853.64 | 1.056 (1.054 to 1.057) | 110 to 114 | 134.7 |
| 12 | 1784.52 | 1.016 (1.015 to 1.018) | 106.5 to 108.4 | 134.4 |
| 15 | 1778.38 | 1.014 (1.012 to 1.016) | 106.2 to 107.9 | 133.5 |

The totals of runs 8, 11 and 15 are those of their rival B, that of run 12 lies in its rival B's range as well. Run 8 has GpSimd late to the first low part again, by 3.3 us. In run 11 items 2 to 5 of a pair are at 17.2, and item 1 at 23 to 25: the meetings at the end of item 0, as in run 9. Run 12 takes the output sum away from there and item 1 falls to 18.4: theory A by place, but not by its total, as items 0 and 4 now take 0.8 to 1.1 more than 17.2 and the pair stays at 106.5 and up. In run 15 item 1 is at 17.2, and item 0 rises to 19.2, since in item 5's end the state's low part, let go by the third difference, holds the gate step for 2.23 us instead of 0.47: theory A by item 1 alone. Rival C's sign, item 0 over 18.5, is there too, but TensorE waits for the first agg low part and not for the corner sum. That VectorE's sum of work sets the time, as rival B has it, isn't shown by the totals: in run 15 items 1 to 3 of a plain pair run at 17.2, and what is left stands at the fronts of items 0 and 4. None is faster than the kernel before. The best, run 15, has its plainest pairs at 106.2 to 106.5, level with 106.8 before; its pairs 1 to 14 together take 4 us more than before, and its first pair 17 more.

## Why the prediction missed

- **Part 1** held: an item without waits is 17.2 us, so the 18 more matmuls cost what the counts say, and the rival with dearer short products is out. That rival's estimate came from figures of the page "TensorE: Matmul & The Clock Gate" of the Trainium skill, section "Back-to-back issue gap"; by it an item would have gone up by 0.9 us, where it went down by 0.6.
- **Part 2** held where nothing else stands: items 1, 3 and 4 at 17.2. Its sum for VectorE did not: 17.0 us an item (1633.4 / 96) against 15.4 to 16.7, as a held-off step counts as busy. The total lies in the range of the rival in which VectorE is the bound everywhere (over 1876); the items at 17.2 speak against that rival.
- **Part 3** held in mechanism and size: 3.5 and 3.6 us longer in items 0 and 5, against 3.6, with the difference ending behind the state's low part. Counted from the item's start the sum ended at 12.8 us (12.8 forecast), the state's low part at 14.9 (14.9), the bank sum at 16.0 (16.2). Run 2 shows the cause that was argued: 2 us of the stand are the low part's, 1.3 the sum's.
- **Part 4** held in size: item 2 1.0 (1.2 forecast), item 5 1.6 (1.1): 39 us instead of 34. Item 5 stands behind the mask, as forecast. For item 2 the number is in part luck: the halves of the output sum are held as forecast, but the offset in item 1, which the prediction names only for item 4, adds 1.4 us, and without it (run 6) item 2 doesn't stand.
- **Part 5** failed by size: start and end +5, ends 0 and 12; measured +28 (first pair +27.4 less 1.6 that parts 1, 3 and 4 make there, end 2.2). Its words were that of the eight weight sums most lie beside matmuls. They don't: runs 7, 10, 13 and 14 show that the first item, up to its fourth block, is a chain of weight work on the other engines, not TensorE's. The step took the price of one GpSimd part (1.15) and didn't follow the order in which three engines pass eight sums on. Some 6 of the 28 are products at half speed behind these stands.
- **A term was not there**: what TensorE's clock does behind a stand of 3.3 us, 20 us behind the stands of part 3, which run 3 took away. The kernel before ran at 0.997, so its steady part has no row of it; the forecast put stands of 3.6 us on TensorE and charged only their length.

With measured sizes the sum comes to 1754.1 - 58 + 106 + 39 + 28 + 20 = 1889, against 1892.1; the 3 us left are of the order of the late transposes, which wait 5.7 us in six places in the lines above. With the prediction's upper ends for parts 4 and 5 (45 and 12) its sum is 1861, and with its 24 for transposes 1885, not the 1893 that it gives; a first pair of 28 and the clock are in neither.

What stays open: how much of the first pair's items 2 and 4 could be had by another order of the second and third layers' sums (not tried alone), what the clock costs in the first pair by itself, and why it falls behind some 3.3 us stands and not behind others of the same length.

## What to carry to other kernels

When a change shortens the busiest engine, follow the two or three engines that feed it through the new order with their exclusions: here 0.6 us an item gained on TensorE was given back more than three times over, and keeping one pair of instructions on VectorE and GpSimd apart got 62 us back (run 2). Price a stand twice, by its length and by the slower products behind it, and price a one-time preparation as a chain, not by its parts. A mending that moves a late step in the order may only move the loss, as long as the other engine, and each queue that waits for the moved step, stays as it was (runs 1, 4 and 9, and run 5 in part).

## What the runs showed of the hardware

- The same 3.3 us stand of TensorE was followed by 5.8 us at a granted clock of 0.51 in one pair and by none in another; 18 added products of 384 columns in each such stand, which nobody reads, made the kernel 22 us faster.
- VectorE steps of 0.41 to 0.47 us with two SBUF operands took 1.37 to 2.34 us one after the other, each held by the next of GpSimd's instructions, while sums with one operand in a bank kept their 0.68 us beside the same instruction.
- A stand of 10.2 us in the first item, filled with products, left the item no shorter (35.3 against 34.2 us), though the clock from 30 to 38 us rose from 0.55 to 1.00.
